# A decoder layer: the scaling product of the quantised hidden rows goes from VectorE to GpSimd for seven of eight tiles

## The edit

GpSimd takes the rows times ratios of tiles 1 to 7, after its two scale operations; the one of tile 0 stays on VectorE. The minimum with `gm[:, 3:4]` (the reciprocal of the floor), which VectorE's instruction did along with the product, is now taken once, by GpSimd, on the ratios of tiles 1 to 7 in place. From tile 2 on each product waits until tile t - 2 is done with its buffer.

```diff
@@ gpsimd @@
             nc.gpsimd.tensor_scalar(hso[:, :, :], hs[:, 0, :, OH:], hfloor[:, :], None, ALU.max).then_inc(s["constants"], 1)
             nc.gpsimd.tensor_scalar(hs[:, 2], hs[:, 0], hfloor[:, :], gm[:, 1:2], ALU.max, ALU.mult)\
                 .then_inc(s["constants"], 1)
+            nc.gpsimd.tensor_scalar(hs[:, 1, 1:], hs[:, 1, 1:], gm[:, 3:4], None, ALU.min).then_inc(s["constants"], 1)
+            pool.wait_ge(s["constants"], 5)
+            for t in range(1, NT):
+                if t >= 2:
+                    pool.wait_ge(s["hq_ready"], 2 * t - 2)
+                nc.gpsimd.tensor_tensor(blocks(hy[:, t % 2, :]), spread(hs[:, 1, t, :], P, NBH), blocks(H[:, t, :]), ALU.mult)\
+                    .then_inc(s["e_ready"], 1)
@@ vector @@
             over_scale(0)
             for t in range(NT):
-                if t + 1 < NT:
-                    over_scale(t + 1)
                 if t >= 2:
                     x_add(t - 2)
                 quantise(t)
```

## The program it belongs to

```python
def _fp8_block_qdq(v):
    vb = v.reshape(*lead, C // BLK, BLK)                       # BLK = 16
    s = jnp.maximum(jnp.max(jnp.abs(vb), axis=-1, keepdims=True) / FP8_MAX, 1e-08)
    q = (vb / s).astype(jnp.float8_e4m3fn).astype(jnp.float32) * s
    return _ste(vb, q).reshape(*lead, C)

def _quant_act(x2d, reorder_index, select_num):
    g = jnp.maximum(jnp.max(jnp.abs(x2d)) / GSCALE_DIV, 1e-08) # one number for the whole tensor
    xr = (x2d / g)[:, reorder_index]
    n = xr.shape[1] - select_num                               # select_num = 128
    normal = _fp8_block_qdq(xr[:, :n])
    outl = xr[:, n:]
    q1 = _fp8_block_qdq(outl)
    q2 = _fp8_block_qdq(outl - q1)
    return jnp.concatenate([normal, q1, q2], axis=1), g
...
h = jax.nn.silu(gate) * up
Am, gm = _quant_act(h, ri_mid, SELECT)
y = Am @ Wd.T * gm
```

## Where the time went without the edit

| what | before |
|---|---|
| median of 3 runs | 1583.81 us (1578.1 to 1586.64) |
| the profiled execution's own time | 1583.72 us |
| its span | 1581.9 us |
| busy shares of the span: PE, DVE, ACT, POOL | 91%, 82%, 53%, 20% |
| 1482.0 to 1492.0 us: busy PE, DVE, ACT, POOL; granted clock | 0.00, 6.14, 5.47, 4.25 us; 0.50 |
| 1513.0 to 1523.4 us (one tile of the second half): the same | 9.52, 9.99, 5.83, 0.00 us; 1.00 |
| line 2056, rows times ratios on DVE, x8 | mean 1646 ns, starts 1481.7 to 1549.7 us |

### Its profile

One profiled execution on the slowest core, in us unless ns is written; L12 is line 12 of the kernel. 1 busy time (PEld: TensorE's weight loads), 2 busy tenths in 40 slices (PEclk: granted clock), 3 DMA queues, 4 the chain that ended last, 5 costly groups with the idle time before them and its releaser, 6 DMA issues. The chain is left out here.

```text
span 1581.9 us, 33837 instructions
## 1 busy us (share of the span) xinstructions
PE 1436.6 (91%) x14015; PEld 905.3 (57%) x14015; DVE 1301.1 (82%) x1879; ACT 832.8 (53%) x1364; POOL 319.4 (20%) x283
## 2 busy tenths in 40 slices
PE   6778899999999999999999999878988897898598
PEld 4556556656656666666566565434445466565344
DVE  5698987987987997997987997579888968677696
ACT  3565564564564564564564653446666656222254
POOL 2011220210210211201202202623333332121100
PEclk9999999999999999999999999989999999999799
DMA  7011311311311311301301302010111105000000
GB/s 217 17 36 46 101 41 33 110 40 33 111 36 36 111 33 39 108 28 41 111 18 41 108 3 77 19 25 11 50 45 36 45 4 179 1 0 0 0 21 34
DMA packets 82351, 80.98 MB, mean 51 GB/s; under 512 B 15728, under 2 KB 63600, under 8 KB 82224
## 3 DMA queue, kind: packets, MB, share of 16 engines
q1 hardware_dynamic: 72768, 54.29, 11.2%
q0 software_dynamic: 9312, 24.66, 5.0%
q10 hardware_dynamic: 144, 0.16, 0.1%
HBM read 66.45 MB, written 12.65 MB: 50 GB/s over the span
## 5 line engine op out<-in xcount | busy, mean ns | idle before, releaser
L851 PE MATMUL OB<-o,aT 128*128 128x512 f16 x1488 | 326.1, 379 | 4.8 <-DVE o L590 4.8
L438 ACT ACTIVATE room_four<-PJ 64x512 f32<-64x512 f32 (+1 forms) x384 | 227.9, 593 | 94.1 <-PE PJ L851 89.9
L851 PEld LDWEIGHTS OB<-o,aT 128*128 128x128 f16 x1488 | 145.0, 98 | 181.9 <-DVE o L590 8.3
L851 PE MATMUL PJ<-w,room_whole 128*128 128x128 f16 x3072 | 186.1, 222 | 6.2 <-ACT room_four L438 6.2
L851 PEld LDWEIGHTS PJ<-w,room_whole 128*128 128x128 f16 x3072 | 180.7, 99 | 15.5 <-ACT room_four L438 8.7
L851 PE MATMUL PJ<-room_whole,w 128*128 128x512 f16 x768 | 171.5, 379 | 1.8 <-DVE lv L590 1.1
L438 ACT ACTIVATE lv<-PJ 128x512 f16<-128x512 f32 x64 | 38.1, 596 | 198.3 <-PE PJ L851 198.3
L415 POOL DMA_DIRECT2D scratch<-unit x22 | 12.7, 582 | 562.0 <-DVE unit L721 562.0
L851 PEld LDWEIGHTS PJ<-room_whole,w 128*128 128x128 f16 x768 | 73.3, 98 | 86.4 <-issue 2.9
L1227 POOL TENSOR_TENSOR x_qs<-x_qs,x_qsum 128x1024 f32<-128x1024 f32 x32 | 60.8, 1901 | 166.1 <-DVE x_qsum L1285 166.1
L763 DVE TENSOR_REDUCE k_raw<-s_sb 128x16 f32<-128x1024 f32 x32 | 39.0, 1220 | 51.2 <-ACT s_sb L534 51.2
(11 more groups left out here) (286 smaller groups left out, 3020.1 us busy)
## 6 DMA issues: line engine op xcount, KB each, us to landing
w_raw<-w_q SPq DMA_DIRECT2D x32, 256.0 KB, 2.8
w_raw<-w_lv SPq DMA_DIRECT2D x32, 256.0 KB, 3.8
room_down<-w_o SPq DMA_DIRECT2D x8, 1024.0 KB, 5.8
room_down<-w_lo SPq DMA_DIRECT2D x8, 1024.0 KB, 9.1
scratch<-unit POOLq DMA_DIRECT2D x20, 256.0 KB, 2.6
p_down<-scratch_d SPq DMA_DIRECT2D x4, 688.0 KB, 7.1
X<-x SPq DMA_DIRECT2D x8, 256.0 KB, 7.5
kv_raw<-w_k SPq DMA_DIRECT2D x8, 256.0 KB, 4.1
```

Source lines behind the costliest of these rows:

```text
L438: return nc.scalar.activation(dst, src, ACT.Copy, scale=scale)
L851: last = nc.tensor.matmul(out, lhs(a), rhs(b), start=(n == 0), stop=(n == 3 * len(pairs) - 1))
```

## A guess before measuring

It took the steady middle to be bound by a 10.4 us round of waits between TensorE and ScalarE; 1583.8 + 5.9 (late start) + 1.5 (clock) = 1591.2 us, predicted as 1591, between 1586.5 and 1595.

## Timing with the edit

The kernel needs nearly the same time, 0.36% more.

The kernel after the change took 1588.86 us (median of 20 runs, 1581.78 to 1593.78), the kernel before 1582.95 us (20 runs beside it, 1576.97 to 1586.82). The ratio is 1.0036, 95% interval 1.0026 to 1.0047: 5.9 us slower, between 4.1 and 7.4 by the interval.

What follows compares the result with a forecast made beforehand.

Steps and rivals of the forecast that it cites:

- late start: Start of the second half: GpSimd's floor and tile 1 product land late, so TensorE's second-bank subtraction comes 5.9 us later.
- the clock: TensorE just after waking: some 6 us more idling keeps the granted clock low for longer, adding 1.5 us.
- nothing lost or gained in the later tiles: Steady middle: the 10.4 us round runs between TensorE and ScalarE, so moving seven products off VectorE shortens nothing.
- its own terms, 1492.1 + 3.4 + 2.8: Tile 1: last ratios end at 1492.1, GpSimd's floor takes 3.4 us, its product 2.8 us, landing at 1498.5.
- VectorE only gets idle time: Steady middle: VectorE is outside the round, so losing its 1.65 us product from seven tiles gives idle time, shortening nothing.
- GpSimd's product costs nothing: Steady middle: GpSimd's products, started at the same point, would end some 3 us before ScalarE wants them.
- 0.4 us of idle per tile: Steady middle: VectorE is busy 9.99 of 10.4 us per tile, a slack of only 0.4 us.
- strongest way to the other side: Later tiles: the round follows VectorE, six tiles gain 1 us each; 1584 us, or 1582 if the clock costs nothing.

## Afterwards

### Why the prediction was right

The forecast was 5.9 us for a late start and 1.5 us for the clock, together 1591 us, and nothing lost or gained in the later tiles. Measured were 1588.9 us, 5.9 us over the kernel before (ratio 1.0036, 1.0026 to 1.0047). The side and the main cause were right. One step was wrong, the late start was priced too high, and that the total came so near owes something to luck, since the two errors have opposite signs.

The second half of the feed-forward part is counted here from VectorE's reciprocal of the floor to the start of its last addition to X: 96.6 us before, 103.0 after. TensorE's subtraction is the group of matmuls that takes ScalarE's first (high) copy of a transposed tile off that tile again; it cannot start before that copy.

- **The main cause is the late product of tile 1.** The product waits for GpSimd's scale operations and its new minimum over 602 ratios, and ScalarE's in-order list has the magnitudes of that product ahead of the copies of tile 0 that TensorE needs. After the change TensorE's subtraction of tile 1 starts 31.7 us into the second half instead of 26.5, which is 5.3 of the 6.3 us by which the second half grew. With tile 1 alone on GpSimd and all later tiles back on VectorE the second half lasted 101.7 us, 5.0 us more than before. With ScalarE's two magnitudes moved behind the first copies, and GpSimd's product as late as before, it lasted 98.5 us: that order passes the delay on. The 1.9 us that are left there are VectorE's, which GpSimd's minimum and product held up by 2.8 us in tile 0.
- **GpSimd's operations were priced too high.** The forecast gave the minimum 3.4 us and had the product land 16.9 us into the second half (1498.5 us in the trace before; its own terms, 1492.1 + 3.4 + 2.8, make 1498.3). The minimum took 1.8 us, the product 2.7, and it landed at 15.6. The price came from one row, GpSimd's scale operation of 688 elements in 3.83 us, whose first 1.3 us fell together with VectorE's second rounding step; where VectorE stood idle the same operation took 2.66 us. TensorE's subtraction of the second bank of tile 0 was about 4.5 us late (19.5 us into the second half against 15.0), not 5.9.
- **The clock costs something, and how much is open.** The forecast had TensorE idle some 6 us just after waking and added 1.5 us for a longer stay at the low level. TensorE idled 3.7 us right after its first transposes. In stretches of 2 us the granted clock was 0.50 (1.2 GHz), then 0.56 and from 1500 us on 1.00 (2.4 GHz) before the change, 18.4 us into the second half; after it 0.50 up to 1502 us, then 0.88 and 1.00 from 1504 us, 25.8 us into it. So the sixteen products behind the first subtractions took 5.82 us instead of 5.00. These 0.8 us and the 4.5 are the 5.3 us of the start in this pair of executions. But the products vary from execution to execution: in the four profiled kernels in which TensorE did not pause ahead of them they took 5.00, 4.73, 4.14 and 3.96 us, in the two with the pause of 3.7 us 5.82 and 6.02. The means differ by 1.5 us, so the forecast's size is not refuted.
- **"VectorE only gets idle time" was wrong.** It was argued that taking a 1.65 us product from an engine that is not in the round shortens nothing. That is true: with the products of tiles 2 to 7 on GpSimd and cut to half their width (a kernel that leaves the other half out) VectorE idled 0.72 us per tile, and the second half lasted 96.9 us, no less than before. It was also argued that GpSimd's product costs nothing since ScalarE wants it only 3 us after its end, and that overlooks who else is stopped. GpSimd's 2.54 us product holds VectorE's first rounding step, which reads two tiles of SBUF: 3.48 us instead of 1.58. VectorE saves 1.56 us per tile (the spacing of the product to its successor) and pays 1.90. Its round goes from 10.54 to 10.88 us, and from tile 4 to tile 6 TensorE's subtractions are 10.75 to 10.89 us apart instead of 10.39. That is 1.1 of the 6.3 us. With only tiles 2 to 7 on GpSimd at full width the second half lasted 98.9 us, 2.2 more than before; at half width the rounding step took 2.31 us.
- **The parts overlap.** 5.0 us for tile 1 alone and 2.2 for tiles 2 to 7 alone make 7.2, and together they cost 6.3: a TensorE that is late anyway gives VectorE a lead that it uses up first (after the change the subtractions of tiles 1 to 3 are still 10.4 us apart). In the forecast the start (7.4 us against 5.3) and the missing hold-up (1.1 us) cancelled in part.
- **Where VectorE's slack stood before.** The forecast read 0.4 us of idle per tile from a busy share of 9.99 in 10.4 us, and its strongest way to the other side was built on it: a round that follows VectorE, with 1 us gained in each of six tiles. (That sum was off as well: 1583.8 + 5.9 + 1.5 - 6 make 1585.2 us and without the clock 1583.7, not 1584 and 1582.) The starts of the first rounding step before the change are 10.54 us apart (38.70, 49.25, 59.80 us into the second half), with gaps of some 30 ns between instructions only. VectorE was slower than TensorE's 10.39 us and lived on a lead that lasted just to the last tiles: TensorE's wait for ScalarE ahead of its subtractions, 0.93 us in tile 1, was down to 0.17 in tile 6. It had no slack for an instruction that is held 1.9 us.

The Trainium skill, "SBUF — State Buffer", section "🔬 SBUF: two separate sides", says that VectorE and GpSimd share one pair of ports as an exclusive lock: whoever starts first has it for the whole instruction, and a VectorE instruction with two SBUF inputs is stopped by a GpSimd one that reads SBUF. For GpSimd's products this trace agrees, in both directions: 3.48 against 1.58 us for VectorE when it came second, 3.81 against 2.54 us for GpSimd when it did, and 0.75 us unchanged for VectorE's addition with one input in PSUM. For GpSimd's minimum it does not: VectorE's product of 1376 elements with both inputs in SBUF started 0.12 us into the 1.79 us of the minimum and took 2.08 us instead of 1.59. Held to the end of the minimum it would have taken about 3.3 us. With a minimum of 516 elements (1.58 us) it took 2.00 us. Why this form held VectorE only 0.4 to 0.5 us was not tried.

What stays open: how the 5.0 us of the start divide between the minimum (1.8 us) and the product itself (2.7 us) was read from the trace, not tried. The ratios alone carry the total of 5.9 us but none of the shares: 1.0016 (0.9998 to 1.0034) for tile 1 alone, 1.0020 (1.0003 to 1.0037) with the magnitudes moved and 0.9998 (0.9982 to 1.0015) for tiles 2 to 7 alone cannot be told from each other, and the two that should differ by 3.1 us lie 0.6 us the other way round. The shares rest on the lengths of the second half, one profiled execution for each kernel.

### What to carry to other kernels

Before work goes from VectorE to GpSimd, look at what VectorE will be running at that moment. Here it read two SBUF tiles and stood still until GpSimd's product ended, so a GpSimd product of 2.54 us cost VectorE 1.90 us where it had saved 1.56. And look at the first piece apart from the steady ones: where an in-order engine has the wait for the new, slower producer ahead of copies that the bottleneck needs, one late product can cost more (5.0 us here) than all the others (2.2). When a row is used as a price, check what overlapped it.

### What the runs showed of the hardware that had not been expected

GpSimd's first instruction behind the reduction over partitions starts late in all six kernels. In the trace before the reduction ends at 1480.88 us and the next instruction starts at 1487.75, 6.87 us later, though what it waits for was there at about 1483.4 us; after the change the gap was 7.66 us, and in the other four kernels 6.86 to 7.46. That gap is on the chain of waits in every one of these kernels, because VectorE's product of tile 0 with `hs[:, 2]` waits for the scale operation that follows it. Where the gap comes from was not tried.

GpSimd's costs per element differ by form: 2.54 us for a product of 1376 elements, 1.85 ns each, undisturbed; 2.66 us for an operation of 688 elements with two scalars from tiles, 3.9 ns each. So the form with one tensor input was the dearer one per element here.
